# Third phase written out step by step with its PE and ACT orders dealt anew; expert weights of the last phase loaded in part during the third

### What is the reference?

```python
x = x + linear_attention(layernorm(x), ...)      # phase a
x = x + head_mixture(layernorm(x), ...)          # phase b
x = x + geometric_attention(layernorm(x), ...)   # phase c, "third phase"
x = x + expert_choice(layernorm(x), ...)         # phase d, "last phase"

def geometric_attention(x, wq, wk, wv, wo, head_dirs, scale):   # 16 heads
    q3, k3 = heads(x @ wq, 3), heads(x @ wk, 3)                 # 3 numbers per head
    v = heads(x @ wv, 8)
    scores = (q3 @ k3.T) * scale + outer(q3 @ head_dirs, k3 @ head_dirs)
    attn = softmax(where(causal, scores, -inf))                 # 512 x 512 per head
    return join_heads(attn @ v) @ wo

def expert_choice(x, gate_w, gate_b, w1, w2):                   # 32 experts, top 8 rows each
    probs = softmax(x @ gate_w.T + gate_b, axis=rows)
    vals, idx = top_k(probs.T, 8)                               # per expert
    merged = sum_k(x[idx] * vals)                               # one row per batch and expert
    h = gelu([merged, 1] @ w1)                                  # w1: 32 x 129 x 512
    o = [h, 1] @ w2                                             # w2: 32 x 513 x 128
    return zeros.at[idx].add(o * vals)
```

### Which lines change?

1. The loop of the third phase is gone: each engine gets all 18 steps as straight instructions.
2. Within a slot, PE's order is new. `out_part` goes in halves of 8 matmuls, the first after `second` 1 and the second after `second` 3; before, its 16 matmuls stood together after `second` 3. `fill` 2, `fill` 0 and `fill` 1 of the pairs ahead now each stand between two groups of `second`.
3. ACT does a slot's five exponentials one after the other; before, the second part of proj, a use of bank 7 and the copy of bank 6 stood between the fourth and the fifth, and now the use of bank 7 stands ahead of the first and the rest behind the fifth.
4. The uses of bank 7 have other places in the step, and with them their companions on DVE and POOL.
5. The weights of the first two groups of experts and three of the eight b1 are loaded in the last step with work for the third phase (step 15), into SBUF that both phases share. In the last phase the other loads of w1 and w2 follow, and then the five other b1, into the room of `xT` and `dev`, once the gates have been computed.
6. In the gate stage of the last phase, PE turns x of the next group before it waits for the chosen rows, and ACT and DVE are ordered to match.

```diff
 LN_EPS = 1e-5
 LN_STEPS = 2 * T + 1
+GROUP, EARLY, EARLY_B1 = 4, 2, 3
 class Chain:
...
         if 0 <= n < B:
             put(0, 1, "c1")
             put(4, 0, "back0")
-            put(6, 0, "back1")
+            put(6, 1, "back1")
         if 1 <= n <= B:
-            put(0, 0, "back2")
-            put(2, 1, "back3")
+            put(1, 0, "back2")
+            put(3, 0, "back3")
             put(3, 1, "turn")
...
         if n + 2 < B:
             put(1, 1, "proj")
-            put(3, 0, "v")
+            put(2, 1, "v")
         if n + 3 < B:
-            put(6, 1, "xnT")
+            put(7, 1, "xnT")
         return us
     START = ["xnT", "proj", "v", "xnT"]
...
         block = ctx.enter_context(nc.Block())
         misc = PS[:, MISC, :]
-        def steps_of(emit, j_loop):
-            emit(-1, -1)
-            emit(0, 0)
-            with j_loop(0, (B - 4) // 4) as j:
-                for m in range(1, 5):
-                    emit(j * 4 + m, m)
-            for n in range(B - 3, B + 1):
+        def steps_of(emit):
+            for n in range(-1, B + 1):
                 emit(n, n)
         def batch_of(name, n):
...
             def step(n, kind):
                 if 0 <= kind < B:
                     move_c(n, kind % 2, 1)
+                if kind == B - 1:
+                    early.load(sp)
                 if kind + 2 < B:
                     if kind == -1:
                         sp.wait_ge(keys_filled, 6)
...
                 for p in range(PAIRS):
                     if 0 <= kind < B:
                         causal(n, p)
-                    if p == 1 and 0 <= kind < B:
+                    if p == 0 and 0 <= kind < B:
                         c_parts(n, 1, use_of(n, kind, "c1") + 1)
-                    if p == 2 and 0 <= kind and kind + 1 < B:
+                    if p == 0 and 0 <= kind and kind + 1 < B:
                         place_v(n + 1, (kind + 1) % 2, misc_base(n, kind))
                     if p == 2 and kind + 2 < B:
                         third_part(n + 2)
-                    if p == 4 and kind + 3 < B:
+                    if p == 2 and kind + 3 < B:
                         ln(n + 3)
...
                 if 1 <= kind < B:
                     gate_deviation(n, n - 1)
-            steps_of(step, pool.Fori)
+            steps_of(step)
         @block.scalar
         def _(act):
...
             def step(n, kind):
                 for p in range(PAIRS):
                     here = 0 <= kind < B
+                    name, m = use_at(n, kind, p, 0)
+                    if name:
+                        run_use(name, batch_of(name, n), m)
                     if here:
-                        for i in range(4):
+                        for i in range(5):
                             exps(n, p, i)
                     if p == 2 and kind + 2 < B:
                         second_part(use_of(n, kind, "proj") + 1)
-                    name, m = use_at(n, kind, p, 0)
-                    if name:
-                        run_use(name, batch_of(name, n), m)
                     if p % 2 == 1 and p >= 3 and here:
...
                     if p == 1 and 1 <= kind <= B:
                         take_out(n - 1, GROUPS - 1)
-                    if here:
-                        exps(n, p, 4)
                     name, m = use_at(n, kind, p, 1)
                     if name:
                         run_use(name, batch_of(name, n), m)
-            steps_of(step, act.Fori)
+            steps_of(step)
         @block.tensor
         def _(pe):
...
             EXC = [0, BANK, 2 * BANK, BANK + 3 * P]
-            def out_part(b, gr, late, par):
-                if not late:
+            def out_part(b, gr, late, second_half, par):
+                if not late and not second_half:
                     pe.wait_ge(masked, b * PAIRS + 2 * gr + 2)
...
                     if not (isinstance(b, int) and b == 0 and gr == 0):
                         pe.wait_ge(oT_ready, b * GROUPS + gr)
-                for j in ((1, 2) if late else (0, 3)):
-                    for g in range(NG):
-                        h = gr * NG + g
-                        last = nc.tensor.matmul(PS[g * VW:(g + 1) * VW, OUTB, j * P:S], v[:, par, j, h, :],
-                                                ex[:, h % HALF, EXC[j]:EXC[j] + S - j * P],
-                                                start=(j == 0), stop=(j == 2), skip_group_check=True)
-                if late:
+                j = ((0, 3), (1, 2))[late][second_half]
+                for g in range(NG):
+                    h = gr * NG + g
+                    last = nc.tensor.matmul(PS[g * VW:(g + 1) * VW, OUTB, j * P:S], v[:, par, j, h, :],
+                                            ex[:, h % HALF, EXC[j]:EXC[j] + S - j * P],
+                                            start=(j == 0), stop=(j == 2), skip_group_check=True)
+                if late and second_half:
                     last.then_inc(in_out, 1)
             def run_use(name, b, m):
...
                         fill(n + 1, p + 1, i, nxt)
                     elif p + 1 == PAIRS and kind + 2 < B:
                         fill(n + 2, 0, i, par)
+                def meet(p, second_half):
+                    if p >= 2 and 0 <= kind < B:
+                        out_part(n, p // 2 - 1, p % 2, second_half, par)
+                    if p < 2 and 1 <= kind <= B:
+                        out_part(n - 1, GROUPS - 1, p, second_half, nxt)
                 for p in range(PAIRS):
                     here = 0 <= kind < B
+                    if here:
+                        second(n, p, 0, par)
                     if kind + 1 < B:
                         fill(n + 1, p, 2, nxt)
                     if here:
-                        second(n, p, 0, par)
                         second(n, p, 1, par)
+                    meet(p, 0)
                     name, m = use_at(n, kind, p, 0)
                     if name:
                         run_use(name, batch_of(name, n), m)
+                    if here:
+                        second(n, p, 2, par)
                     ahead(p, 0)
                     if here:
-                        second(n, p, 2, par)
                         second(n, p, 3, par)
-                    if p >= 2 and here:
-                        out_part(n, p // 2 - 1, p % 2, par)
-                    if p < 2 and 1 <= kind <= B:
-                        out_part(n - 1, GROUPS - 1, p, nxt)
+                    meet(p, 1)
                     ahead(p, 1)
                     if here:
                         second(n, p, 4, par)
...
                             run_use(own, name, batch_of(name, n), m)
                 for p in range(PAIRS):
                     here = kind + 1 < B
+                    take(p - 1, 0)
                     if here:
                         largest(n + 1, p, 0)
-                    take(p - 1, 0)
-                    if p == 6 and kind + 3 < B:
+                        largest(n + 1, p, 1)
+                    if p == 4 and kind + 3 < B:
                         xn_of(n + 3)
                     if p == 7 and 1 <= kind < B:
                         gate_stats_of(own, n, n - 1, use_of(n, kind, "out"))
-                    if p == 3 and kind + 3 < B:
+                    if p == 2 and kind + 3 < B:
                         stats_of(own, n + 3)
-                    if here:
-                        largest(n + 1, p, 1)
-                    if p - 1 in (0, 1, 4):
+                    if p - 1 in (1, 4, 6):
                         if here:
                             largest(n + 1, p, 2)
                         take(p - 1, 1)
...
         def sem(name):
             return ctx.enter_context(nc.semaphore("d_" + name))
-        w1_sb, w2_sb = sb("w1", [P, E, HID]), sb("w2", [P, E, CH * C])
-        b1, b2 = sb("b1", [P, N_B1, HID]), sb("b2", [P, EG, C])
+        w1_sb, w2_sb = sb("w1", [P, E - EARLY * GB, HID]), sb("w2", [P, E - EARLY * GB, CH * C])
+        b2 = sb("b2", [P, EG, C])
         gwT = sb("gwT", [P, E])
         half = sb("half", [P, 1])
         stats, mv = sb("stats", [P, T, 6]), sb("mv", [P, T, 2])
...
         mT = sb("mT", [P, E, BW])
         res, placed = sb("res", [P, 2, C]), sb("placed", [P, NGR, C])
+        def w1_of(e):
+            return early.w1[:, e, :] if e < EARLY * GB else w1_sb[:, e - EARLY * GB, :]
+        def w2_of(e):
+            return early.w2[:, e, :] if e < EARLY * GB else w2_sb[:, e - EARLY * GB, :]
+        def b1_of(g):
+            return early.b1[:, g, :] if g < EARLY_B1 else xT[:, g - EARLY_B1, :] if g < EARLY_B1 + GB else dev[:, :]
         hid, hidT = logit, chosenT
...
         bias_loaded = sem("bias_loaded")
         gw_turned, gwT_ready = sem("gw_turned"), sem("gwT_ready")
-        w1_loaded = [sem("w1_loaded%d" % g) for g in range(EG)]
-        w2_loaded = [sem("w2_loaded%d" % g) for g in range(EG)]
-        b1_loaded = [sem("b1_loaded%d" % g) for g in range(EG)]
```

(100 more changed lines are left out.)

### What did one profiled run look like?

The page is one execution under the profiler, slowest core; times in us unless marked ns, Lnnn a source line. Parts: engine busy times, 40 slices in busy tenths (PEclk is TensorE's granted clock), DMA queues, the critical chain, the costliest instruction groups (busy, mean ns, idle before and its releaser), DMA issues. The chain is left out here.

```text
span 2265.0 us, 50493 instructions
## 1 busy us (share of the span) xinstructions
PE 2019.8 (89%) x16753; PEld 1051.9 (46%) x16753; DVE 1804.1 (80%) x3160; ACT 1467.3 (65%) x3202; POOL 1193.6 (53%) x1306
## 2 busy tenths in 40 slices
PE   6999977999999999999999999848888888888865
PEld 3666652444444444444444444424444444444343
DVE  6788764788988888988888988678887888888344
ACT  5777643776776776776776777526776776777631
POOL 5455424666668766668766667024554554545400
PEclk9999995999999999999999999958999999999987
DMA  3000000000000000000000000021111212121075
GB/s 84 2 2 2 2 17 0 1 1 0 0 0 0 0 0 0 0 0 0 0 0 0 0 0 1 1 58 55 59 55 51 65 48 57 51 64 50 3 246 173
DMA packets 69608, 65.01 MB, mean 29 GB/s; under 512 B 9153, under 2 KB 59938, under 8 KB 69410
## 3 DMA queue, kind: packets, MB, share of 16 engines
q1 hardware_dynamic: 68498, 61.70, 9.0%
q10 hardware_dynamic: 912, 0.79, 0.1%
HBM read 44.90 MB, written 17.56 MB: 28 GB/s over the span
## 5 line engine op out<-in xcount | busy, mean ns | idle before, releaser
L1754 DVE TENSOR_REDUCE c_nmax<-banks 128x2 f32<-128x1024 f32 (+3 forms) x512 | 403.0, 818 | 96.1 <-PE banks L1628 90.9
L736 POOL TENSOR_TENSOR b_vprod<-b_xvg,b_wv 128x1280 f32<-128x1280 f32 x124 | 320.4, 2604 | 275.4 <-DVE b_wv L1033 271.8
L772 ACT ACTIVATE b_prob<-banks,b_nmax 128x512 f32<-128x512 f32 x512 | 350.7, 698 | 40.5 <-DVE b_nmax L1004 40.5
L1442 POOL TENSOR_SCALAR_AFFINE_SELECT c_ex<-c_ex 128x256 f32<-128x256 f32 x512 | 202.8, 408 | 318.0 <-ACT c_ex L1516 214.0
L1004 DVE TENSOR_REDUCE b_nmax<-banks 128x2 f32<-128x1024 f32 x256 | 307.3, 1220 | 70.1 <-PE banks L891 53.8
L1516 ACT ACTIVATE c_ex<-banks 128x512 f32<-128x512 f32 x512 | 277.6, 594 | 94.4 <-PE banks L1643 91.2
L783 ACT ACTIVATE b_probT<-banks 128x512 f32<-128x512 f32 x512 | 289.3, 612 | 74.2 <-PE banks L901 74.2
L901 PEld LDWEIGHTS banks<-ident,b_prob 128*128 128x128 f32 x2048 | 227.1, 142 | 164.3 <-ACT b_probT L783 86.6
L891 PE MATMUL banks<-b_k,b_q 64*128 64x512 f32 x1024 | 273.9, 639 | 15.2 <-ACT b_prob L772 12.2
L901 PE MATMUL banks<-ident,b_prob 128*128 128x128 f32 x2048 | 276.6, 278 | 3.4 <-ACT b_probT L783 3.4
L912 PE MATMUL banks<-b_probT,b_v 128*64 128x512 f32 x1024 | 275.5, 617 | 0.0
(11 more groups left out here) (259 smaller groups left out, 3561.4 us busy)
## 6 DMA issues: line engine op xcount, KB each, us to landing
d_w<-in_L_ffn_w SPq DMA_DIRECT2D x16, 1024.0 KB, 15.2
c_stack<-c_parts SPq DMA_DIRECT2D x186, 64.0 KB, 2.0
c_k<-c_stack SPq DMA_DIRECT2D x124, 96.0 KB
c_q<-c_stack SPq DMA_DIRECT2D x64, 96.0 KB
x<-in_L_attn_x SPq DMA_DIRECT2D x16, 256.0 KB, 2.9
out<-x SPq DMA_DIRECT2D x16, 256.0 KB, 3.7
d_b<-in_L_ffn_w SPq DMA_DIRECT2D x8, 256.0 KB
c_q<-c_shifts SPq DMA_DIRECT2D x64, 12.0 KB
```

Of the source, the lines that this page charges most:

```text
L736: own.ran(nc.gpsimd.tensor_tensor(vprod[:, heads], xvg[:, i, 0:VC].rearrange("p (a e k) -> p a e k", a=1, e=E).to_broadcast([P, H // 2, E, ...
L772: nc.scalar.activation(prob[:, par, hh, i, :], PS[:, 2 * (i % 2) + hh, :], ACT.Exp, bias=nmax[:, par, i, hh:hh + 1], accum_out=den[:, h + ...
L1442: ins = nc.gpsimd.affine_select(out=blocks[:, :, at, :], in_=blocks[:, :, at, :], compare_op=ALU.is_ge, fill=0.0, base=0, pattern=[[0, 2], ...
L1754: last = nc.vector.tensor_reduce(nmax[:, hf, t, hh:hh + 2], PS[:, buf:buf + 2, c0:c0 + (t + 1) * P], AX.X, ALU.max, negate=True)
```

### How fast was the old version?

| | us |
|---|---|
| device time, median of 3 runs (2268.55 to 2269.84) | 2268.56 |
| the profiled execution's own time | 2266.79 |
| its span in the trace | 2265.0 |
| PE busy in the span | 2019.8 (89%) |
| DVE busy | 1804.1 (80%) |
| ACT busy | 1467.3 (65%) |
| POOL busy | 1193.6 (53%) |

### Faster or slower?

Run time went down by 2.4%.

| | before | after |
|---|---|---|
| device time, median | 2268.56 us | 2213.35 us (4 runs, 2211.73 to 2217.66) |
| ratio, 95% interval | | 0.9758 [0.9741, 0.9775] |
| span of the profiled execution | 2265.0 us | 2212.2 us |
| third phase, from 1480 us to the last phase | 682.1 us | 649.3 us |
| one step of the third phase (the usual one of the steps 2 to 12, no loop return in it) | 38.30 us | 36.60 us |

What follows compares the result with a forecast made beforehand. The prediction took the third phase as bound by a ring of PE, ACT and DVE, PE closest to its limit. Loop -8, slot order -15, late b1 -9 and gate stage -3 sum to -35: 2234 us, range 2210 to 2257 us.

Steps and rivals of the forecast that it cites:

- the new places of the small products: Third phase: no gain put down; named only as possibly putting a bank round trip or DVE wait on the ring.
- the new order of the gate stage: Last phase: turning x ahead should hide a third of PE's 9.0 us of waits for chosen rows, -3 us.
- The loop: Third phase: two windows with a return lack matmuls worth 4.6 and 4.1 us; both should go, -8 us.
- The order in a slot: Third phase: value product in halves saves a quarter of PE's idle time, 0.13 us a slot over 120 slots, -15 us.
- DVE as the limit of what follows: Third phase: DVE, 86% busy, limits the gain, so only a quarter of PE's idle time was counted.
- The risk named: Third phase: shared-bank round trip or DVE wait costs 0.4 us a slot, 48 us, about 2297 us; slower at 0.07.
- the ring of the three engines: Third phase, steady part: PE, ACT and DVE wait for each other, rather than one full engine; PE closest to its limit.
- The late b1: Last phase: DVE waits 9.5 us for b1; loading a quarter of the weights in the third phase's tail saves -9 us.

### Why was the prediction right in its direction and short of the size?

The kernel went from 2268.56 to 2213.35 us, 55 us, inside the range of 2210 to 2257 us, where 35 us were forecast. The main cause is the third phase: its steps became 1.70 us shorter, 38.30 to 36.60 us, because small products no longer sit where PE must wait for DVE, and because the product of the exponentials with the values no longer stands as one block between ACT and its scores. With the two returns of its loop, the third phase gave 32.8 of the 52.8 us by which the spans differ. The last phase gave the other 20.0 us. Two steps of the prediction failed: it put nothing down for the new places of the small products, which gave 9.2 us, and it put 3 us down for the new order of the gate stage, which gave 12.2 us.

Steps of the third phase, with PE's listed waits for DVE and for ACT in the stretch from 1650 to 2020 us, all from traces:

| small products | order in a slot | step, us | PE waits for DVE, us | PE waits for ACT, us |
|---|---|---|---|---|
| old places | old, loop kept | 38.30 | 25.6 | 13.6 |
| old places | old, loop written out | 38.54 | 21.7 | 16.6 |
| new places | old | 37.97 | 7.9 | 15.7 |
| new places | new, value product whole | 37.69 | 3.3 | 30.2 |
| new places | new (the kernel after) | 36.60 | 0.3 | 11.0 |
| old places | new | 41.46 | 25.5 | 21.9 |

- The loop: 8 us were forecast, from the matmuls missing in the windows with a return. With the loop written out alone the kernel took 2261.45 us, 6.5 us less than the kernel before beside it (2267.94 us). The returns did give back 8.4 us, but the straight steps were 0.24 us longer. The term was right to a fifth; what lengthened the steps was not found.
- The order in a slot: 15 us were forecast, a quarter of PE's idle time, because ACT would find its banks sooner, with DVE as the limit of what follows. The gain of the third phase without the loop is 25.5 us (from traces, the phase's end at 2154.8 and 2129.3 us). Of this, 12.0 us are the halves of the value product: with the product in one piece and all else as after, the steps took 37.69 us and the phase ended 12.0 us later. Another 4.3 us came with the rest of the new order. These 16.3 us are close to the 15 forecast, but partly by luck, for the mechanism held only in part. The halves did what was said: with the product in one piece ACT waited 103.2 us for the scores in the 370 us and PE 30.2 us for ACT, in halves 95.7 and 11.0 us. Against the old order, though, ACT did not find its scores sooner: with the loop written out alone it waited 83.3 us for them, and 17.6 us for other products, which went away; in all 100.9 us became 95.7. And DVE was not the limit. PE's idle time fell by two thirds, from 41.3 to 13.6 of 370 us (from the kernel with the loop written out), and PE is now busy for 96% of the time.
- The new places of the small products: no gain was forecast, they were named only as a risk. With the new places and the old order in a slot the steps took 37.97 us and the phase ended 9.2 us earlier than with the loop written out alone. This is what the prediction lacked in the third phase, and it stood in the trace of before: in every step PE waited 1.0 us for DVE to empty bank 7 ahead of the value projection, and about 1.0 us for the maxima. The prediction looked for PE's loss at ACT.
- The risk named, a round trip through the shared bank on the ring of the three engines, is real: with the new slot order and the old places of the small products the steps took 41.46 us, and the kernel 2285.91 us, 0.8% slower than before. ACT then stood 3.2 us in each step for the value projection with the exponentials behind it. The new places are what keeps the new order from this, so the two changes are no sum: the order costs 2.9 us a step with the old places and gains 1.4 us with the new ones.
- The late b1: 9 us were forecast for the wait of 9.5 us. With the early loads alone the wait went, and the last phase behind its gate stage took 45.9 us instead of 55.2, 9.3 us less. The size was right. (The whole last phase became only 7.7 us shorter: its gate stage took 49.2 us instead of 47.7 in that trace, with a granted clock of 0.81 instead of 1.00 in the first 10 us.) In the kernel after, the part behind the gate stage took 47.4 us, and a wait of 2.1 us for b1 is left, as the shorter gate stage asks for b1 earlier.
- The gate stage: 3 us were forecast, a third of PE's 9.0 us of waits for the chosen rows. It became 12.2 us shorter, 47.7 to 35.5 us. This is the term that was most mis-sized. It was sized by PE's waits; what PE's order cost was seen on DVE, which stood 6.7 and 5.6 us ahead of groups 2 and 3 until PE had turned their x. Part of the gain is PE's clock: for the same 373 matmuls of the stage PE was busy 30.5 us at a mean granted clock of 0.77 before, and 26.0 us at 0.88 after, while its idle time fell from 17.3 to 9.4 us. The 16 transposes of x for group 2, behind a wait of 4.63 us for the chosen rows, had taken 3.72 us, and took 2.24 us after. The prediction had no term for this.
- These two terms were added up as if they were independent. They are not. With the gate order alone the kernel took 2264.96 us, 0.9991 of before with an interval that touches 1: its gate stage took 36.8 us instead of 47.7, and the 11 us turned into wait, as DVE then stood 21.1 us instead of 9.5 for the same b1. In both kernels DVE gets it 65 us after the phase began, behind 16 MB of weights, which move at some 385 GB/s in the stretch where the queue is full. The gate order pays only when the weights come early. The Trainium skill, page "DMA: Bandwidth & Descriptors", section "Queues, rings and completion order", says that each DMA engine takes the descriptors of a ring in order; the b1 that lands behind all the weights issued ahead of it agrees.

The parts measured in the third phase, 7.3 (loop, in the traces), 9.2, 4.3 and 12.0 us, make up its 32.8 us by their order; in another order they would be shared out otherwise, as the 41.46 us show. Each is a difference of single traces, in which the start-up of the phase differs by a microsecond or two.

### What carries over to other kernels?

Size a new order of work by the engine that stands still at the end of the chain (here DVE, 6.7 and 5.6 us), not by the waits of the engine whose order is changed, and look at PE's waits for every engine, not for one. Before two gains are added, ask whether one transfer or one bank releases both: a shorter stage in front of a late load is worth nothing until the load comes earlier. In an in-order queue, do not put an operation that waits on a round trip ahead of work that the critical ring needs (3.2 us a step here); and try cutting a block of a microsecond that stands between two uses of a double buffer, which was worth 12 us here.

### What did the runs show of the hardware?

- A return of the loop cost 4.5 and 3.9 us in its step. PE stood 3.73 us and 3.19 us without work. Over the 12 us from 1728 us and from 1884 us on the granted clock was 0.86, so PE ran for a part of them at the lower of its two levels, 1.2 and 2.4 GHz; the four transposes of a small product behind the first return took 1.02 us instead of 0.66. The Trainium skill, page "Advanced Engine Details and Errata", section "Control Flow Timing", gives a compare-and-branch about 108 ns; the whole return is some 40 times that, so it is more than one branch. What it consists of was not tried.
- Written-out steps with the same orders took 38.54 us instead of 38.30 us. In this kernel the straight instructions were not free of a price; its cause stays open. It did not come with more traffic on the queues that the profile calls `instruction`: in 1650 to 2020 us these moved 1.05 MB with the loop and 0.70 MB without.
- PE's busy time rose though its work is the same: 1650 to 2020 us has 356.4 us for 4376 matmuls after, and 328.7 us for 4168 with the loop written out alone, 81.4 and 78.9 ns each. It is the cut product that packs less well: with the product in one piece and all else as after, 4268 matmuls took 335.7 us, 78.7 ns each. The 16 matmuls of a slot took 1.28 us in one piece, and 1.06 and 0.43 us, 1.49 us in all, in halves. The step is shorter all the same.
